# An attention stage whose output projection moves from the start of the next head group to the end of its own

## The chip, the cores and the metric

The kernel runs on one core of a Trainium2 chip. The time is that of one launch in microseconds (us). Five engines have queues of their own, each executed in order: TensorE (PE: matmuls, with its weight loads as a second row, PEld), VectorE (DVE), ScalarE (ACT), GpSimd (POOL) and SyncE (SP, which issues the transfers here). They meet through semaphores.

## The reference

A model of four layers on 1024 tokens (4 sequences of 256) of width 256, in float32. The change is in the attention of the last layer:

```python
h = rmsnorm(x, ln1_w)
q = (h @ wq).reshape(b, s, H, HD)          # H, HD = 16, 128; wk, wv alike
scores = jnp.einsum("bqhd,bkhd->bhqk", q, k) / np.sqrt(HD)
scores = jnp.where(causal, scores, -1e9)
attn = jax.nn.softmax(scores, axis=-1)
ao = jnp.einsum("bhqk,bkhd->bqhd", attn, v).reshape(b, s, H * HD) @ wo
x = x + ao
h = rmsnorm(x, ln2_w)                      # a mixture of 16 experts follows
```

## The kernel before

The last layer's attention runs over 8 groups of two heads (`GROUPS`), written out one after the other by `each_group`. A group is worked off in steps, and the list `PLAN` gives their order by name (`LAST_PLAN` for the last group). All four engines walk the same list in `body` and each does its own part of a step, so the list sets the order of every queue. With g the group and n the number in the name:

- **C4 to C11**: the group's projections, each a chunk of 512 columns in bank n % 2: V is C4 to C7 (L2436, twelve matmuls of 256 columns), Q and K of the second head C8 to C11 (L2445, six matmuls of 512). Weights and activations are split into a high and a low part (`WH`, `WL`, `XH`, `XL`), and a product is three matmuls. The bank is copied out by ACT for even n (L2213), by DVE for odd n (L2295). At C4, C6, C8 and C10 ACT also rounds a quarter of the next group's weights (`WH`, L2198), and POOL makes the low part (`WL`, L2170), which SP's next load of weights and D0 wait for.
- **D0 to D3**: C0 to C3 of the next group (Q and K of its first head), done in this one.
- **S0 to S7**: scores of a unit (head and sequence; units 0 to 3 are the first head), on PE at L2478 and L2479; then DVE reduces to the maximum (L2310) and scales it (`nm`, L2314); ACT takes the exponentials (L2230). S n waits until the reduction of S n-2 has left its bank.
- **N**: DVE's reciprocal of the sums and the scaling (`PN`, L2318, L2323). **T**: PE's transposition (L2486) and ACT's copy (`PT`, L2238). **A**: PE's product with V (L2497, L2499), ACT's copy `AH` (L2246) and DVE's rest `AL` (L2329).
- **O0 to O3**: the output projection of the *previous* group: a chunk of 512 columns over both heads, six matmuls (L2454) in bank n % 2; then DVE adds the bank to the residual `XC` (L2335). O0 waits for the last `AL`; O2 and O3 wait for the additions of O0 and O1; C4 and C5 for those of O2 and O3. The first group has no O.
- **W0 to W3** in `LAST_PLAN`: the last group's own output projection; M, Q, R, X are parts of the next norm.

Of the kernel before, what the change touches and what calls it, by code (L numbers as in the profile page):

```python
# [20 lines left out]
P = 128  # L21
# [3 lines left out]
W = 512  # L25
# [92 lines left out]
def chunk(t, j):  # L118

    return halves(t)[:, bass.ds(j * W, W)]  # L120
# [1606 lines left out]
def later(g):  # L1727

    return not isinstance(g, int) or g >= 1
# [3 lines left out]

PLAN = """S0 O0 S1 O1 N0 O2 S2 N1 O3 C4 S3 C5 T0 C6 T1 N2 C7 N3 A0 C8 T2 C9 C10 A1 A2 T3
    S4 S5 C11 N4 N5 A3 D0 S6 T4 S7 D1 N6 T5 N7 D2 A4 T6 A5 T7 D3 A6 A7""".split()

LAST_PLAN = """S0 O0 S1 O1 N0 O2 N1 O3 C4 C5 C6 T0 C7 T1 S2 A0 C8 S3 N2 A1 C9 N3 T2 C10 T3 A2 C11 A3
    S4 W0 S5 W1 N4 Q0 S6 N5 T4 M0 S7 N6 T5 A4 N7 T6 A5 R0 T7 A6 X0 A7 W2 W3""".split()


# [3 lines left out]
def is_last(g):  # L1750
    return isinstance(g, int) and g == GROUPS - 1
# [10 lines left out]
def unit(g, n):  # L1762

    return ((n // 2) % 2, 2 * (n // 4) + n % 2) if is_last(g) else (n // 4, n % 4)


def out_chunk(g, n):

    return (n % 2, n // 2) if is_last(g) else (n // 2, n % 2)


def steps_of(g):

    for step in LAST_PLAN if is_last(g) else PLAN:
        kind, n = step[0], int(step[1:])
        if kind == "D":
            yield "C", n, g + 1
        elif kind == "O":
            if later(g):
                yield "O", n, g - 1  # L1780
        else:
            yield kind, n, g

# [278 lines left out]
def layer3(nc, k, io):  # L2062

    scale = float(HD) ** -0.5
    with ExitStack() as ctx:
# [49 lines left out]
        evac = (evac0, evac1)  # L2115
# [167 lines left out]
        def _(v):  # L2283
# [9 lines left out]
            def evacuated(g, n):  # L2293
                if n % 2 == 1:
                    evacuate(v, g, n, lambda out, in_: v.tensor_copy(out, in_))  # L2295

            def body(g, u, r):
                for kind, n, to in steps_of(g):
                    s = n % 2
                    q = 8 * g + n  # L2300
                    free = later(g) or n >= 2
                    if kind == "C":
                        evacuated(to, n)
                    if kind == "S":
                        v.wait_ge(scores, q + 1)
                        if free:

                            v.wait_ge(normed, 2 * (q - 1))
                        for i, (a, b) in enumerate(((0, P), (P, 3 * P))):
                            v.tensor_tensor_reduce(EX[:, s, a:b], banks[2 + s][:, a:b], MASK[:, 2 * P - (b - a):],  # L2310
                                                   1.0, NEG, ALU.add, ALU.max,
                                                   accum_out=mx[:, s, i:i + 1]).then_inc(rowmax, 1)
                        v.wait_ge(rowmax, 2 * (q + 1))
                        v.tensor_scalar(nm[:, s], mx[:, s], -scale, None, ALU.mult).then_inc(negmax, 1)  # L2314
                    if kind == "N":

                        v.wait_ge(expd, 2 * (q + 1))
                        v.reciprocal(rr[:, s], rs[:, s]).then_inc(recd, 1)  # L2318
                        v.wait_ge(recd, q + 1)
                        if free:  # L2320
                            v.wait_ge(turned, q - 1)
                        for i, (a, b) in enumerate(((0, P), (P, 3 * P))):
                            v.tensor_scalar(PN[:, s, a:b], EX[:, s, a:b], rr[:, s, i:i + 1], None,  # L2323
                                            ALU.mult).then_inc(normed, 1)
                    if kind == "A":
                        v.wait_ge(ah, q + 1)
                        head, b = unit(g, n)
                        at = (head, slice(b * SEQ, (b + 1) * SEQ))
                        v.tensor_tensor(AL[:, at[0], at[1]], banks[6 + s][:, 0:SEQ], AH[:, at[0], at[1]].bitcast(F32),  # L2329
                                        ALU.subtract).then_inc(al, 1)  # L2330
                    if kind in "OW":
                        m, half = out_chunk(to, n)
                        j = 2 * m + half
                        v.wait_ge(wo, 4 * to + n + 1)
                        v.tensor_tensor(chunk(k.XC[:], j), chunk(k.XC[:], j), banks[n % 2][:], ALU.add).then_inc(added, 1)  # L2335
                    if kind == "M":
                        normb.means(v, 0)
                    if kind == "R":
                        normb.factors(v, 0)
                    if kind == "X":  # L2340

                        v.wait_ge(proj, 12 * GROUPS)
                        normb.normalise(v, 0)
                        normb.low(v, 0)
# [66 lines left out]
        def _(pe):  # L2411
# [46 lines left out]
            def body(g, u, r):  # L2458
                slot = 0 if u is None else (1 + u) % 2
                for kind, n, to in steps_of(g):  # L2460
                    s = n % 2
                    q = 8 * g + n
                    free = later(g) or n >= 2
                    if kind == "C":
                        project(to, slot if n >= 4 else 1 - slot, n)
                    if kind == "S":
                        head, b = unit(g, n)

                        for c in (8 * head + b // 2, 8 * head + 2 + b // 2):
                            at = made_at(g, c)  # L2470
                            pe.wait_ge(evac[at % 2], 6 * g + at // 2 + 1)
                        if free:

                            pe.wait_ge(rowmax, 2 * (q - 1))
                        at = b * SEQ
                        out = banks[2 + s]

                        pe.matmul(out[:, 0:P], Q[:, head, at:at + P], K[:, head, at:at + P], start=True, stop=True)  # L2478
                        pe.matmul(out[:, P:3 * P], Q[:, head, at + P:at + SEQ], K[:, head, at:at + SEQ],  # L2479
                                  start=True, stop=True).then_inc(scores, 1)  # L2480
                    if kind == "T":
                        pe.wait_ge(normed, 2 * (q + 1))
                        if free:
                            pe.wait_ge(pt, q - 1)
                        for i in range(3):
                            mm = pe.transpose(banks[4 + s][:, i * P:(i + 1) * P], PN[:, s, i * P:(i + 1) * P], k.IDF[:])  # L2486
                        mm.then_inc(turned, 1)
                    if kind == "A":
                        head, b = unit(g, n)

                        pe.wait_ge(pt, q + 1)
                        at = made_at(g, 4 + b)
                        pe.wait_ge(evac[at % 2], 6 * g + at // 2 + 1)
                        if free:
                            pe.wait_ge(al, q - 1)
                        out = banks[6 + s]
                        pe.matmul(out[:, 0:SEQ], V[:, 2 * b, head * HD:(head + 1) * HD], PT[:, s, 0:SEQ],  # L2497
                                  start=True, stop=False)
                        pe.matmul(out[:, P:SEQ], V[:, 2 * b + 1, head * HD:(head + 1) * HD], PT[:, s, SEQ:3 * P],  # L2499
                                  start=False, stop=True).then_inc(av, 1)  # L2500
                    if kind == "O":
                        if n == 0:
                            pe.wait_ge(al, 8 * to + 8)
                        if n < 2:

                            pe.wait_ge(evac[s], 6 * g + 2)
                        else:
                            pe.wait_ge(added, 4 * to + n - 1)
                        output(to, 1 - slot, n, (0, 1)).then_inc(wo, 1)
                    if kind == "W":  # L2510
                        if n < 2:

                            pe.wait_ge(al, 8 * g + 4)
                            pe.wait_ge(evac[s], 6 * g + 6)
                        else:

                            pe.wait_ge(al, 8 * g + 8)
                            pe.wait_ge(normb.xn, 2)
                        output(g, slot, n, (0, 1)).then_inc(wo, 1)
                    if kind == "M":  # L2520
                        pe.wait_ge(added, 4 * g + 2)
                        normb.add_up(pe, 0)
                    if kind == "X":
                        normb.spread_out(pe, 0)
# [139 lines left out]
```

## Time and profile before

| | us |
|---|---|
| median of 3 runs | 913.05 (911.63 to 916.0) |
| the profiled execution | 911.63 |
| its span in the profile | 909.9 |
| PE busy in the span | 771.2 (85%) |
| DVE, ACT, POOL busy | 575.4, 416.6, 237.5 |

The page gives each engine's busy time. Below, five more views are read: time windows (busy time of each engine in a stretch), timelines of one engine, and the chain, that is the work that ended last, followed back from the end. Times in a timeline count from the start of the span. A matmul's printed length includes its way through the array, so the next one often starts before it has ended; "x2" is two records of one instruction group merged. In brackets stands how long the engine had been idle and what released it. The attention's seven equal groups lie between about 381 and 628 us, each 36.07 us after the last.

### The profile page before, as it was taken

How to read it: one execution, taken by the hardware profiler on the slowest of the kernel's cores; microseconds unless marked ns; L12 is line 12 of the kernel's file. 1: busy time of each engine (PE TensorE's matmuls, PEld its weight loads, DVE VectorE, ACT ScalarE, POOL GpSimd, SP SyncE). 2: the span in 40 equal slices, each digit the busy share in tenths (PEclk: the TensorE clock that was granted, in tenths of full speed). 3: DMA queues.
4: the chain of work that ended last, by engine and by line, in shares of the span. 5: the costliest groups of instructions: out<-in, count | busy, mean ns of one | idle time of the engine just before them, and what ended most of it. 6: DMA issues, size and time to landing. Idle time of an engine off the chain costs nothing.

```text
span 909.9 us, 11223 instructions
## 1 busy us (share of the span) xinstructions
PE 771.2 (85%) x3633; PEld 581.4 (64%) x3633; DVE 575.4 (63%) x1269; ACT 416.6 (46%) x857; POOL 237.5 (26%) x245
## 2 busy tenths in 40 slices
PE   1986786986875446899999999999878899999997
PEld 0433454643543135788888888888767688888885
DVE  6998899889989894555756566556545233323323
ACT  6894212234414545564564555544435233333332
POOL 6310101401041520221021120120103345545554
PEclk9998898789786777799999999999999999999999
DMA  4000004824120002110110110101000532233421
GB/s 147 3 0 1 0 0 144 347 64 143 40 68 23 1 0 71 69 47 1 47 48 1 47 48 3 36 1 36 0 2 3 139 113 61 58 89 86 105 53 47
DMA packets 37230, 49.84 MB, mean 55 GB/s; under 512 B 18526, under 2 KB 29894, under 8 KB 35510
## 3 DMA queue, kind: packets, MB, share of 16 engines
q1 hardware_dynamic: 36118, 46.90, 16.6%
q0 software_dynamic: 768, 2.10, 0.7%
q8 instruction: 30, 0.49, 0.2%
q10 hardware_dynamic: 288, 0.14, 0.1%
q14 instruction: 26, 0.21, 0.1%
HBM read 42.99 MB, written 6.13 MB: 54 GB/s over the span
## 4 chain that ended last, share of the span: by engine, by line
PE 54%; DVE 2%; ACT 2%; DMA 1%; issue 1%; POOL 0%; SPq 0%; DVEq 0%; ACTq 0%
PE bank L1962 15%; PE bank L2445 10%; PE bank L1978 7%; PE bank L2454 5%; PE bank L2436 5%; PE bank L2497 3%; PE bank L2479 3%; PE bank L2486 2%; PE bank L2499 1%; PE bank L2478 1%; DMA RAW<-l_attn 1%; PE bank L1691 0%; DMA TW_l<-routed 0%; DVE AL L2329 0%; PE bank L1667 0%
## 5 line engine op out<-in xcount | busy, mean ns | idle before, releaser
L2017 DVE TENSOR_TENSOR B_l<-bank,TW_l 128x512 f32<-128x512 f32 (+1 forms) x50 | 34.3, 690 | 138.1 <-PE bank L1962 129.2
L2050 POOL TENSOR_TENSOR HL_l<-H_l,HH_l 128x512 fp32r<-128x512 f32 (+1 forms) x50 | 65.4, 1309 | 144.6 <-ACT HH_l L2028 144.6
L2170 POOL TENSOR_TENSOR WL<-RAW,WH 128x512 fp32r<-128x512 f32 x32 | 40.9, 1283 | 213.3 <-ACT WH L2198 213.3
L2230 ACT ACTIVATE EX<-EX,nm 128x128 f32<-128x128 f32 (+1 forms) x128 | 57.1, 447 | 66.7 <-DVE nm L2314 66.7
L1962 PE MATMUL bank<-XH,WH 128*128 128x512 f32 (+1 forms) x200 | 80.1, 401 | 3.1 <-ACT ROWW L2278 1.6
L1962 PE MATMUL bank<-XL,WH 128*128 128x512 f32 (+1 forms) x200 | 80.3, 402 | 0.0
L1962 PE MATMUL bank<-XH,WL 128*128 128x512 f32 (+1 forms) x200 | 80.1, 401 | 0.0
L2037 ACT ACTIVATE S_l<-bank 128x512 f32<-128x512 f32 (+1 forms) x50 | 29.7, 597 | 85.3 <-PE bank L1962 85.3
L155 POOL TENSOR_TENSOR WV<-EUK,V 128x512 f32<-128x512 f32 x16 | 23.7, 1487 | 150.5 <-DVE GAIN L244 115.7
L1945 POOL TENSOR_TENSOR WL<-RAW,WH 128x512 fp32r<-128x512 f32 x39 | 50.7, 1300 | 30.9 <-ACT WH L1939 30.9
L2445 PE MATMUL bank<-XH,WH 128*128 128x512 f32 x128 | 57.1, 446 | 1.3 <-DVE XL L1716 1.3
L2445 PE MATMUL bank<-XH,WL 128*128 128x512 f32 x128 | 51.2, 400 | 0.0
L2445 PE MATMUL bank<-XL,WH 128*128 128x512 f32 x128 | 51.1, 399 | 0.0
L2310 DVE CUSTOM_DVE_ANT_0 EX<-bank,MASK 128x128 f32<-128x128 f32 (+1 forms) x128 | 40.6, 355 | 14.8 <-PE bank L2479 12.5
L2028 ACT ACTIVATE HH_l<-H_l 128x512 fp32r<-128x512 f32 (+1 forms) x50 | 31.6, 632 | 40.3 <-PE bank L1978 34.4
L2329 DVE TENSOR_TENSOR AL<-bank,AH 128x256 fp32r<-128x256 f32 x64 | 26.4, 422 | 34.1 <-ACT AH L2246 34.1
L1962 PEld LDWEIGHTS bank<-XH,WH 128*128 128x128 f32 (+1 forms) x200 | 38.4, 192 | 13.2 <-ACT ROWW L2278 1.9
L474 ACT ACTIVATE MARK<-SC,THR 128x1536 bf16<-128x1536 bf16 (+1 forms) x30 | 43.1, 1509 | 5.0 <-PE bank L687 5.0
L1978 PE MATMUL bank<-HH_l,WH 128*128 128x512 f32 (+1 forms) x100 | 39.7, 397 | 5.4 <-POOL HL_l L2050 5.4
L1962 PEld LDWEIGHTS bank<-XH,WL 128*128 128x128 f32 (+1 forms) x200 | 38.2, 191 | 9.2
L1962 PEld LDWEIGHTS bank<-XL,WH 128*128 128x128 f32 (+1 forms) x200 | 37.9, 190 | 9.1
L239 DVE RECIPROCAL DF<-DF 128x512 f32<-128x512 f32 x12 | 40.1, 3345 | 0.1
(298 smaller groups left out, 2082.2 us busy)
## 6 DMA issues: line engine op xcount, KB each, us to landing
RAW<-l_attn SPq DMA_DIRECT2D x8, 1024.0 KB, 4.9
WE<-l_experts SPq DMA_DIRECT2D x1, 6144.0 KB, 22.7
RAW<-l_experts SPq DMA_DIRECT2D x9, 512.0 KB, 3.7
TW_l<-routed SPq DMA_DIRECT2D x16, 256.0 KB, 5.0
RAW<-l_w SPq DMA_DIRECT2D x3, 1024.0 KB
TW_l<-routed SPq DMA_DIRECT2D x14, 192.0 KB, 3.4
RAW<-l_experts SPq DMA_DIRECT2D x9, 256.0 KB, 4.3
sorted_x<-ZERO SPq DMA_DIRECT2D x1, 1920.0 KB, 8.1
```

The source lines that it names most:

```text
L239: v.reciprocal(k.DF[s][:], den).then_inc(k.g_rec, 1)
L474: act.activation(MARK[:, n % RING, 0:cols], SC[:, at:at + cols], ACT.Sign, bias=THR[:, i:i + 1]).then_inc(mark, 1)
L1945: pool.tensor_tensor(self.WL[:, i % 2, c], self.RAW[:, i % 2, c], self.WH[:, i % 2, c].bitcast(F32), ALU.subtract).then_inc(self.w_low, 1)
L1962: mm = pe.matmul(self.k.banks[2 * (q % 2) + o][0:rows], w[:, i % 2, at:at + rows], x[:, h, n * W:(n + 1) * W], start=(s == 0), stop=(s == ...
L1978: mm = pe.matmul(self.k.banks[4 + 2 * m + n][:], w[0:rows, i % 2, at:at + P], x[0:rows, q % 4], start=((i, f, s) == (0, 0, 0)), stop=(q >= ...
L2050: pool.tensor_tensor(self.HL[0:rows, q % 4], self.H[0:rows, q % 2], self.HH[0:rows, q % 4].bitcast(F32), ALU.subtract).then_inc(self.h_low, 1)
L2170: pool.tensor_tensor(WL[:, slot, c], RAW[:, slot, c], WH[:, slot, c].bitcast(F32), ALU.subtract).then_inc(w_low, 1)
L2230: act.activation(EX[:, s, a:b], EX[:, s, a:b], ACT.Exp, bias=nm[:, s, i:i + 1], scale=scale, accum_out=rs[:, s, i:i + 1]).then_inc(expd, 1)
L2310: v.tensor_tensor_reduce(EX[:, s, a:b], banks[2 + s][:, a:b], MASK[:, 2 * P - (b - a):], 1.0, NEG, ALU.add, ALU.max, accum_out=mx[:, s, i: ...
L2436: mm = pe.matmul(banks[s][:, (t % 2) * 2 * HD:(t % 2 + 1) * 2 * HD], x[:, h, t * P:(t + 1) * P], w[:, slot, at:at + 2 * HD], start=(i == 0 ...
L2445: mm = pe.matmul(banks[s][:], w[:, slot, at:at + HD], x[:, h, half * W:(half + 1) * W], start=(i == 0), stop=(i == len(passes) - 1))
L2454: mm = pe.matmul(banks[n % 2][:], w[:, slot, at:at + P], x[:, head, half * W:(half + 1) * W], start=(head == 0 and i == 0), stop=(head == ...
```

## The change

`PLAN` no longer has O steps. The output projection of a group is done within it: **P0** and **P1** are the first head's half (three matmuls) of the first two output chunks, into banks 0 and 1, with no signal at their end; **W0** and **W1** add the second head's half in the same banks and signal; **W2** and **W3** are whole chunks. P waits for `AL` of the first head and for the copies of D2 and D3; W0 waits for the last `AL`; W2 and W3 for the additions of W0 and W1. The C and S steps at a group's start are interleaved in another order, also in the first group. `LAST_PLAN` loses its O steps and is otherwise the same from T0 on.

```diff
-PLAN = """S0 O0 S1 O1 N0 O2 S2 N1 O3 C4 S3 C5 T0 C6 T1 N2 C7 N3 A0 C8 T2 C9 C10 A1 A2 T3
-    S4 S5 C11 N4 N5 A3 D0 S6 T4 S7 D1 N6 T5 N7 D2 A4 T6 A5 T7 D3 A6 A7""".split()
-LAST_PLAN = """S0 O0 S1 O1 N0 O2 N1 O3 C4 C5 C6 T0 C7 T1 S2 A0 C8 S3 N2 A1 C9 N3 T2 C10 T3 A2 C11 A3
+PLAN = """S0 C4 S1 N0 C5 C6 N1 T0 C7 S2 C8 T1 A0 N2 S3 C9 A1 T2 N3 C10 A2 T3 C11 A3
+    S4 D0 S5 N4 D1 S6 N5 T4 D2 S7 N6 T5 A4 D3 N7 T6 A5 P0 T7 A6 P1 A7 W0 W1 W2 W3""".split()
+LAST_PLAN = """S0 C4 S1 N0 C5 C6 N1 T0 C7 T1 S2 A0 C8 S3 N2 A1 C9 N3 T2 C10 T3 A2 C11 A3
     S4 W0 S5 W1 N4 Q0 S6 N5 T4 M0 S7 N6 T5 A4 N7 T6 A5 R0 T7 A6 X0 A7 W2 W3""".split()
...
-                    if kind in "OW":
-                        m, half = out_chunk(to, n)
+                    if kind == "W":
+                        m, half = out_chunk(g, n)
                         j = 2 * m + half
-                        v.wait_ge(wo, 4 * to + n + 1)
+                        v.wait_ge(wo, 4 * g + n + 1)
                         v.tensor_tensor(chunk(k.XC[:], j), chunk(k.XC[:], j), banks[n % 2][:], ALU.add).then_inc(added, 1)
...
-                    if kind == "O":
-                        if n == 0:
-                            pe.wait_ge(al, 8 * to + 8)
-                        if n < 2:
-
-                            pe.wait_ge(evac[s], 6 * g + 2)
-                        else:
-                            pe.wait_ge(added, 4 * to + n - 1)
-                        output(to, 1 - slot, n, (0, 1)).then_inc(wo, 1)
-                    if kind == "W":
+                    if kind == "P":
+
+                        pe.wait_ge(al, 8 * g + 4)
+                        pe.wait_ge(evac[s], 6 * g + 8)
+                        output(g, slot, n, (0,))
+                    if kind == "W" and is_last(g):
...
+                    elif kind == "W":
+                        if n == 0:
+
+                            pe.wait_ge(al, 8 * g + 8)
+                        if n >= 2:
+
+                            pe.wait_ge(added, 4 * g + n - 1)
+                        output(g, slot, n, (1,) if n < 2 else (0, 1)).then_inc(wo, 1)
```

In the changed file the same lines stand four lower in number (L2450 for L2454, L2325 for L2329). Three places show what moved.

PE at a group's end, before: A6, A7, then S0 of the next group and O0 (`PT,V` is A, `K,Q` is S, `AH,WH` and its like an output chunk).

```order
L2497 MATMUL bank<-PT,V 128x256
L2499 MATMUL bank<-PT,V 128x128
L2497 MATMUL bank<-PT,V 128x256
L2499 MATMUL bank<-PT,V 128x128
L2478 MATMUL bank<-K,Q 128x128
L2479 MATMUL bank<-K,Q 128x256
L2454 MATMUL bank<-AH,WH 128x512
L2454 MATMUL bank<-AL,WH 128x512
L2454 MATMUL bank<-AH,WL 128x512
```

PE at the same place in the changed kernel: T7, A6, P1, A7, and W0.

```order
L2482 MATMUL bank<-IDF,PN 128x128 x3
L2493 MATMUL bank<-PT,V 128x256
L2495 MATMUL bank<-PT,V 128x128
L2450 MATMUL bank<-AH,WH 128x512
L2450 MATMUL bank<-AL,WH 128x512
L2450 MATMUL bank<-AH,WL 128x512
L2493 MATMUL bank<-PT,V 128x256
L2495 MATMUL bank<-PT,V 128x128
L2450 MATMUL bank<-AH,WH 128x512
L2450 MATMUL bank<-AL,WH 128x512
```

S0 no longer stands between A7 and the first matmuls that need A7's result; three matmuls of P1 stand ahead of A7.

DVE from S7's scaling to the group's end, before: D1's copy, N6, N7, then the AL of A4 and A5, D3's copy, the AL of A6 and A7.

```order
L2314 TENSOR_SCALAR nm<-mx 128x2
L2295 COPY Q<-bank 128x512
L2318 RECIPROCAL rr<-rs 128x2
L2323 TENSOR_SCALAR PN<-EX,rr 128x128
L2323 TENSOR_SCALAR PN<-EX,rr 128x256
L2318 RECIPROCAL rr<-rs 128x2
L2323 TENSOR_SCALAR PN<-EX,rr 128x128
L2323 TENSOR_SCALAR PN<-EX,rr 128x256
L2329 TENSOR_TENSOR AL<-bank,AH 128x256 x2
L2295 COPY K<-bank 128x512
L2329 TENSOR_TENSOR AL<-bank,AH 128x256 x2
```

DVE over the same steps in the changed kernel: N6, A4's AL, D3's copy, N7, the other three AL, and the four additions.

```order
L2310 TENSOR_SCALAR nm<-mx 128x2
L2314 RECIPROCAL rr<-rs 128x2
L2319 TENSOR_SCALAR PN<-EX,rr 128x128
L2319 TENSOR_SCALAR PN<-EX,rr 128x256
L2325 TENSOR_TENSOR AL<-bank,AH 128x256
L2291 COPY K<-bank 128x512
L2314 RECIPROCAL rr<-rs 128x2
L2319 TENSOR_SCALAR PN<-EX,rr 128x128
L2319 TENSOR_SCALAR PN<-EX,rr 128x256
L2325 TENSOR_TENSOR AL<-bank,AH 128x256 x3
L2331 TENSOR_TENSOR XC<-XC,bank 128x512 x4
```

N7 moved behind the AL of A4 and behind D3's copy, and the additions came in at the end.

ACT from T1's copy to T3's, before: T1, A0, C8 with a weight split, T2, C10 with a split, A1 and A2, T3.

```order
L2238 ACTIVATE PT<-bank 128x384
L2246 ACTIVATE AH<-bank 128x256
L2213 ACTIVATE Q<-bank 128x512
L2198 ACTIVATE WH<-RAW 128x512
L2238 ACTIVATE PT<-bank 128x384
L2213 ACTIVATE K<-bank 128x512
L2198 ACTIVATE WH<-RAW 128x512
L2246 ACTIVATE AH<-bank 128x256 x2
L2238 ACTIVATE PT<-bank 128x384
```

ACT in the changed kernel from S2's exponentials to T2's copy: S2, C8 with its split, T1, A0, S3, A1, T2.

```order
L2226 ACTIVATE EX,rs<-EX,nm 128x128
L2226 ACTIVATE EX,rs<-EX,nm 128x256
L2209 ACTIVATE Q<-bank 128x512
L2194 ACTIVATE WH<-RAW 128x512
L2234 ACTIVATE PT<-bank 128x384
L2242 ACTIVATE AH<-bank 128x256
L2226 ACTIVATE EX,rs<-EX,nm 128x128
L2226 ACTIVATE EX,rs<-EX,nm 128x256
L2242 ACTIVATE AH<-bank 128x256
L2234 ACTIVATE PT<-bank 128x384
```

The exponentials of S2 and S3 moved in among these copies.

## Rows read from the trace of the kernel before

**Rows 1.** The page: busy time, share of the span and instructions of each engine.

```profile
PE 771.2 (85%) x3633; PEld 581.4 (64%) x3633; DVE 575.4 (63%) x1269; ACT 416.6 (46%) x857; POOL 237.5 (26%) x245
```

**Rows 2.** Time windows: stretch, its length, each engine's busy time (instructions), TensorE clock, DMA.

```profile
519.99:556.06 36.07, 35.79 (x208) 31.29 (x209) 22.10 (x83) 19.31 (x58) 5.14 (x4) 1.00 0.09 31
```

**Rows 3.** PE's timeline: start, length, engine, line, operation, [idle before <-releaser].

```profile
519.99 0.50 PE L2454 MATMUL bank<-AH,WH 128*128 128x512 f32 x1 [0.28 <-DVE AL L2329]
520.33 0.39 PE L2454 MATMUL bank<-AL,WH 128*128 128x512 f32 x1
...
554.97 0.39 PE L2478 MATMUL bank<-K,Q 128*128 128x128 f32 x2
...
556.06 0.50 PE L2454 MATMUL bank<-AH,WH 128*128 128x512 f32 x1 [0.28 <-DVE AL L2329]
```

**Rows 4.** The same for DVE and ACT: first output addition, last AL and AH of a group.

```profile
521.68 0.69 DVE L2335 TENSOR_TENSOR XC<-XC,bank 128x512 f32<-128x512 f32 x1 [0.98 <-PE bank L2454]
...
555.58 0.42 DVE L2329 TENSOR_TENSOR AL<-bank,AH 128x256 fp32r<-128x256 f32 x1 [0.23 <-ACT AH L2246]
...
555.17 0.38 ACT L2246 ACTIVATE AH<-bank 128x256 fp32r<-128x256 f32 x1 [0.27 <-PE bank L2499]
```

**Rows 5.** The chain in order of time: start, time on the chain, engine and line.

```profile
386.37 0.33 PE bank L2486 x3
386.70 1.43 PE bank L2436 x12
...
395.06 0.43 PE bank L2497 x2
395.49 0.22 PE bank L2499 x2
...
414.09 2.79 PE bank L2454 x12
```

**Rows 6.** Timelines of DVE and ACT: one unit's reduction, its exponentials, the next copy.

```profile
546.40 0.29 DVE L2310 CUSTOM_DVE_ANT_0 EX<-bank,MASK 128x128 f32<-128x128 f32 x1 [0.36 <-PE bank L2479]
...
547.28 0.40 ACT L2230 ACTIVATE EX<-EX,nm 128x128 f32<-128x128 f32 x1 [0.94 <-DVE nm L2314]
...
548.18 0.47 ACT L2238 ACTIVATE PT<-bank 128x384 f32<-128x384 f32 x1
```

**Rows 7.** Timelines of DVE and PE in the last group: AL, reciprocal, transposition.

```profile
648.33 0.42 DVE L2329 TENSOR_TENSOR AL<-bank,AH 128x256 fp32r<-128x256 f32 x1 [0.67 <-ACT AH L2246]
...
649.27 0.15 DVE L2318 RECIPROCAL rr<-rs 128x2 f32<-128x2 f32 x1
...
650.07 0.55 PE L2486 MATMUL bank<-IDF,PN 128*128 128x128 f32 x3 [0.40 <-DVE PN L2323]
```

**Rows 8.** ACT's timeline: a chunk's copy, a weight split, a copy of PT.

```profile
536.24 0.60 ACT L2213 ACTIVATE Q<-bank 128x512 f32<-128x512 f32 x1 [1.00 <-PE bank L2445]
536.73 0.62 ACT L2198 ACTIVATE WH<-RAW 128x512 fp32r<-128x512 f32 x1
537.25 0.48 ACT L2238 ACTIVATE PT<-bank 128x384 f32<-128x384 f32 x1
```

**Rows 9.** Timelines of POOL and DVE: a split, and the small scaling twice.

```profile
529.80 1.28 POOL L2170 TENSOR_TENSOR WL<-RAW,WH 128x512 fp32r<-128x512 f32 x1 [24.04 <-ACT WH L2198]
...
523.01 0.17 DVE L2314 TENSOR_SCALAR nm<-mx 128x2 f32<-128x2 f32 x1
...
529.94 1.17 DVE L2314 TENSOR_SCALAR nm<-mx 128x2 f32<-128x2 f32 x1
```

**Rows 10.** PE's timeline in the first group: second and third S.

```profile
380.96 0.39 PE L2478 MATMUL bank<-K,Q 128*128 128x128 f32 x2
...
381.96 0.46 PE L2478 MATMUL bank<-K,Q 128*128 128x128 f32 x2 [0.17 <-DVE mx L2310]
```

**Rows 11.** Time windows behind the last group's tail, columns as in rows 2.

```profile
670.00:673.00 3.00, 0.41 (x2) 0.37 (x3) 2.44 (x5) 1.50 (x3) 0.00 (x0) 1.00 0.00 0
673.00:676.00 3.00, 3.00 (x10) 2.35 (x9) 0.69 (x1) 0.00 (x0) 0.00 (x0) 0.62 0.00 0
```

More of the change, by code:

```diff
@@ L1777, in steps_of @@
             yield "C", n, g + 1
-        elif kind == "O":
-            if later(g):
-                yield "O", n, g - 1
         else:
```

## Prediction

> **Forecast: slower, 929.7 us against the median of 913.05 (+1.8%).** TensorE is already full in the stage that the change reorders; the change takes no work from it and loses fillers at the places where it must wait.
>
> **What bounds the kernel now.** I read first the page: TensorE (PE) is busy 771.2 us, 85% of the span, more than any other engine [rows 1]. Then the time windows of the stage that runs the plan: between two group ends PE is busy 35.79 of 36.07 us at full clock, while DVE has 22.10 and ACT 19.31; five groups in a row read like this one [rows 2]. Then PE's timeline at a group's end [rows 3], where its one wait sits. From there I count by hand-overs: a step ends when the next matmul could start. A7 hands over at 554.97 (S0 starts), S0 at 555.62, and the first output matmul starts at 556.06. A first matmul after a wait also takes 0.34 to its successor in place of 0.23 (519.99 to 520.33, where twelve matmuls without a wait take 2.79), so a wait costs PE 0.1 more than its gap. The boundary therefore costs 0.44 + 0.11 = 0.55 us, and the work of a group is 36.07 - 0.55 = 35.52. The pieces agree: eight Q/K chunks and four output chunks at 1.395 (12 matmuls take 2.79), four V chunks at 1.43, eight each of A (0.43 + 0.22), S (the same two sizes) and T (0.33) [rows 5]: 35.5.
>
> **What cannot change.** The matmuls of a group are the same ones. An output chunk of six is cut into three and three for two chunks, but 3 x 0.23 twice is 1.39 again. The evacuations, the additions and POOL's four splits per group are the same too. No DMA is added, and SP's loads wait on POOL's splits, which keep their places at C4 to C10. What is left of the sum is waits of PE. The four fillers O0 to O3 at a group's start go; P0 and P1 (0.70 each) come in behind A5 and A6, and W0 to W3 behind A7.
>
> **Cost of a hand-over.** From PE to ACT or DVE 0.20 (A7 to its copy, 554.97 to 555.17), the copy AH to AL 0.41, AL to PE 0.48, or 0.59 with the slow first matmul [rows 3, 4]. A reduction starts 0.88 before the exponentials that use it (546.40, 547.28), and these free ACT 0.90 later [rows 6]. Reciprocal to transposition is 0.80 (649.27, 650.07) [rows 7]. On ACT and DVE the next operation starts about 0.1 before the printed end of the last (a copy of 0.60, then 0.49 later the split of 0.62, then 0.52 later the next) [rows 8]; I take queues that way. So S to T takes at least 0.20 + 0.88 + 1.0 + 0.80 = 2.9 us. In the new plan the PE work between S and T is never under 4.1 us, which covers the chain alone; what counts is the queues, since DVE and ACT run in plan order too. I walked each T, A and C of the new plan against the queues of the three engines.
>
> **1. Boundary, +0.65 per group.** Before: A7, S0, O0. Now: A7, W0, with nothing between, and W0 needs A7's AL. That chain is 1.20 (554.97 to 556.06, and 0.11) [rows 3, 4]; S0 hid 0.65 of it.
>
> **2. W2, +0.35.** W2 writes W0's bank and waits for W0's addition: 0.20 to its start, 0.69 long, 0.05 back, so 0.94 after W0 [rows 3, 4]: O0 hands over at 521.48 (519.99 + 0.11 + 1.39), and its addition starts at 521.68. W1 is now only half a chunk, 0.70: a wait of 0.24, and 0.11. Before, O2 stood three steps behind O0. W3 has 1.4 us of W2 as cover, and C4 and C5 of the next group have W3 and S0: nothing.
>
> **3. C7, +0.26 (0 to 0.5).** Counting from S0's hand-over, PE runs C4 to 1.43, S1 2.08, C5 3.51, C6 4.94, T0 5.27. ACT takes the exponentials of S0 from 1.08, C4's copy from 1.98, its split from 2.47; POOL's split runs 3.17 to 4.45. On DVE N0's scaling would start at 3.22. In the profile a DVE operation of this kind, started 0.14 after POOL's, lasted 1.17 us, to POOL's end, where others take 0.17 [rows 9]. So N0 ends at 4.78, just ahead of T0, but C5's copy, behind it on DVE, runs 4.70 to 5.39, and C7 (same bank) starts 0.16 late, with 0.1 for the restart. If DVE is first by the 0.05 that part the two, nothing is lost; if the small operation before it is caught as well, about 0.5. The Trainium skill ("SBUF — State Buffer", Who interferes with whom) says that such a VectorE operation and a GpSimd one take the same port pair for their whole length, whoever comes first; the row agrees for POOL first. By the same rule, with DVE first POOL would be the one to wait and this term would be 0, 1.8 us less in the sum.
>
> **4. A2, +0.70.** The plan now has A0 ahead of N2 and S3, and T1, A0, N2, S3, A1, T2 close together, all behind C8's copy and split on ACT. With the shift of point 3, ACT starts S2's exponentials at 8.69; C8's copy follows at 9.59, its split (0.49 later) at 10.08, T1's PT (0.52 later) at 10.60 [rows 8], A0's AH at 11.00. AL runs on DVE at 11.41, N2 behind it (0.34) at 11.75, S3's reduction (0.65 later) at 12.40, its exponentials at 13.28, A1's AH at 14.18, T2's PT at 14.51, ready at 15.04. PE has reached A2 by 14.44 (C7 from 5.53: C7, S2, C8, T1, A0, S3, C9, A1, T2, C10 are 8.9). Wait 0.60, and 0.1. In the plan before, C9, C10 and A1 stand between T2 and A2; now only C10 does.
>
> **5. T7, +0.46.** From S4's hand-over PE reaches S7's end at 6.49 and T7 at 10.59. S7 passes DVE and has its exponentials on ACT from 7.57; T5's PT follows at 8.47, A4's AH at 8.84, its AL on DVE at 9.26; D3's copy stands behind that, and N7 behind D3's. That very queue, AL, copy, reciprocal, scaling, T, is in the last group: 648.33 to 650.07, 1.74 us, where PE waited 0.40 [rows 7]. It gives 11.00: wait 0.41, and 0.05 (T's restart is shorter). The other steps have 0.2 to 0.3 us of slack at A4 and A5, more elsewhere, so no wait.
>
> **Once only.** The first group had no O as cover: its third S waited for the first reduction, 381.96 where 381.61 was possible, 0.45 with the restart [rows 10]. C4 now fills that: -0.45. The last group loses its four O, but C4 to C6 stand in; it takes point 3 once, +0.26. Its own tail waits stay.
>
> **Sum.** 0.65 + 0.35 + 0.26 + 0.70 + 0.46 = 2.42 us, seven groups: 16.9; less 0.45, plus 0.26: 16.7. On the profiled execution (911.63 us) that is 928.3. That run was the lowest of three; the median is 1.4 us above it: **929.7**.
>
> **Rivals.**
> - *Only the direct waits.* The queues are looser than in my walk, and only points 1 and 2 remain: 7 x 1.00 - 0.45 = +6.6, 918.2 to 919.6. For it: points 3 to 5 rest on margins of 0.05 to 0.6 us. Against: the queue of point 5 is seen to make PE wait.
> - *Tighter queues.* Hand-overs some 0.3 us later would make A4 and A5 wait too, and lengthen 4 and 5: about 1.0 us more per group, 936.7.
> - *The clock.* PE now has gaps of about 1.1 and 0.2 us close together. After the gap of 2.6 us near the end of the last group the granted clock was 0.62 for three microseconds, 1.2 GHz for most of them [rows 11]; eight or nine matmuls took 0.43 in place of 0.23 there, 1.8 us. Once per group: +12.6, 942. Against: the gap there was twice as long.
> - *Faster.* A6 and A7 are now parted by P1. If A7's AH and AL were held up by those of A6 today, parting them would empty their queue. Should A7's AL then land before PE asks for it, the boundary wait would vanish altogether: 7 x 0.55 + 0.45 = -4.3, 908.7 on the median. It decides in favour of the change once the chain is under the PE work behind A7, and that is now none. Against: AH starts 0.20 after A7 already, and had nothing ahead of it [rows 4].
> - *Nothing to be seen.* The new waits only replace slack, within 0.5% (some 4.6 us, about what a measurement of this kernel can tell from no change).
>
> **How the numbers follow.** Forecast 0.57 (924 to 935), only direct waits 0.19, tighter queues 0.10, clock 0.07, nothing seen 0.04, faster 0.03. The range 918 to 937 takes in the first three, 0.86, and leaves out the clock and what is not slower. Slower 0.93, same 0.04, faster 0.03.
>
> **What would show it.** The distance between two W0 should be near 37.9 us in place of 36.07, with PE's busy time per group the same. PE should wait about 1.1 us at W0 for AL, 0.2 at W2 for XC, and have gaps at C7, A2 (for PT) and T7 (for PN). One DVE scaling per group should last over a microsecond beside POOL's first split. The first S stall of group 0 should be gone, and the clock stay at 1.00. If T7 and A2 are without gaps, points 4 and 5 are wrong; if the boundary gap is under 0.5, the whole reading is.

## The result and the profile after

| | before | changed |
|---|---|---|
| median us | 914.52 (4 runs, 911.63 to 917.62) | 930.65 (4 runs, 929.69 to 932.71) |
| profiled execution's span | 909.9 | 928.6 |

The ratio is 1.0177 (95% interval 1.0153 to 1.0200): slower, by 16.1 us on the medians. The forecast was 929.7, a ratio of 1.018.

The page of the changed kernel, busy time by engine:

```profile
PE 777.7 (84%) x3628; PEld 580.5 (63%) x3633; DVE 576.0 (62%) x1269; ACT 415.5 (45%) x857; POOL 237.6 (26%) x245
```

Against [rows 1], DVE, ACT and POOL have the same busy time to within 1.1 us: they do the same work. PE's row is discussed below.

The time windows of the changed kernel from one W0 to the next (columns as in [rows 2]), and of all seven groups:

```profile
531.21:569.71 38.50, 36.84 (x208) 31.18 (x209) 22.01 (x82) 19.10 (x58) 5.15 (x4) 1.00 0.09 29
...
382.00:645.00 263.00, 252.50 (x1435) 214.22 (x1435) 151.23 (x570) 133.86 (x406) 36.10 (x28) 1.00 0.08 27
```

The distance is 38.50 us where it was 36.07 [rows 2]: 2.43 more per group. The clock is 1.00 throughout.

The wait list of PE over the seven groups (each line: who waited for whom, then the us in total, how often, and the longest):

```profile
PE bank L2450 <- DVE AL L2325: 5.6, 6, 0.9
PE bank L2493 <- ACT PT L2234: 2.4, 7, 0.4
PE bank L2482 <- DVE PN L2319: 1.9, 7, 0.3
```

The window ends just ahead of the seventh wait for AL. Three kinds of wait, once per group each: W0 for `AL`, A2 for `PT`, T7 for `PN`. A short gap hides in the printed length of the matmul before it, so two more appear only in the starts. PE's timeline of the changed kernel, one group from W0 on:

```profile
531.21 0.50 PE L2450 MATMUL bank<-AH,WH 128*128 128x512 f32 x1 [0.93 <-DVE AL L2325]
531.54 0.40 PE L2450 MATMUL bank<-AL,WH 128*128 128x512 f32 x1
...
532.48 0.40 PE L2450 MATMUL bank<-AH,WL 128*128 128x512 f32 x1
532.96 0.50 PE L2450 MATMUL bank<-AH,WH 128*128 128x512 f32 x1
533.29 0.39 PE L2450 MATMUL bank<-AL,WH 128*128 128x512 f32 x1
...
541.42 0.49 PE L2482 MATMUL bank<-IDF,PN 128*128 128x128 f32 x3
541.94 0.39 PE L2432 MATMUL bank<-WH,XH 128*128 128x256 f32 x1
542.16 0.27 PE L2432 MATMUL bank<-WH,XL 128*128 128x256 f32 x1
...
550.70 0.40 PE L2441 MATMUL bank<-XH,WL 128*128 128x512 f32 x1
551.44 0.70 PE L2493 MATMUL bank<-PT,V 128*128 128x256 f32 x2 [0.35 <-ACT PT L2234]
551.98 0.38 PE L2495 MATMUL bank<-PT,V 128*128 128x128 f32 x2
...
565.56 0.40 PE L2450 MATMUL bank<-AH,WL 128*128 128x512 f32 x1
566.23 0.55 PE L2482 MATMUL bank<-IDF,PN 128*128 128x128 f32 x3 [0.27 <-DVE PN L2319]
566.61 0.60 PE L2493 MATMUL bank<-PT,V 128*128 128x256 f32 x2
...
567.96 0.59 PE L2493 MATMUL bank<-PT,V 128*128 128x256 f32 x2
...
569.71 0.50 PE L2450 MATMUL bank<-AH,WH 128*128 128x512 f32 x1 [0.93 <-DVE AL L2325]
```

Read by hand-overs (a matmul of 512 columns hands over after 0.23, an A after 0.65, a T after 0.33, and the first after a wait 0.05 to 0.1 later):

| place | from, to | cost | forecast |
|---|---|---|---|
| W0 | A7's end 568.61, W0 569.71 + 0.11 | 1.21, was 0.55: +0.66 | +0.65 |
| W2 | W1's end 532.71, W2 532.96 + 0.10 | 0.35 | 0.35 |
| C7 | T0's start 541.42 to C7's second 542.16; 0.45 without a gap | 0.29 | 0.26 |
| A2 | C10's end 550.93, A2 551.44 + 0.11 | 0.62 | 0.70 |
| T7 | P0's end 565.79, T7 566.23 + 0.05 | 0.49 | 0.46 |
| sum | | 2.41 | 2.42 |

The wait list names what released W0, A2 and T7. For W2 and C7 it names nothing. W2 started as the first of these two output additions on DVE ended, 0.69 after 532.22:

```profile
532.22 1.39 DVE L2331 TENSOR_TENSOR XC<-XC,bank 128x512 f32<-128x512 f32 x2 [1.06 <-PE bank L2450]
```

The sum leaves 0.02 of the 2.43 open. From the first group's S0 (380.31 before, 381.84 after) to the last group's S2 (641.51 and 659.95) the stage grew by 16.9 us: seven times 2.43, less the first group's stall, plus C7's gap in the last group. The remaining 1.8 us of the two spans' difference lie outside: 1.53 in the layers ahead, which the change doesn't touch, and 0.2 behind.

### The profile page after: what moved, and what is told of

The parts are those of the page before. It is cut to its first block, busy times and chain, and to the rows that moved or that the text cites. A ratio compares the mean times of both kernels' runs of the same rounds, so it can differ in the third digit from the quotient of the medians.

```text
span 928.6 us, 11225 instructions
## 1 busy us (share of the span) xinstructions
PE 777.7 (84%) x3628; PEld 580.5 (63%) x3633; DVE 576.0 (62%) x1269; ACT 415.5 (45%) x857; POOL 237.6 (26%) x245
## 4 chain that ended last, share of the span: by engine, by line
PE 47%; DVE 6%; ACT 4%; issue 2%; DMA 1%; POOL 0%; DVEq 0%; SPq 0%; ACTq 0%
PE bank L1958 15%; PE bank L1974 7%; PE bank L2441 6%; PE bank L2432 5%; PE bank L2450 4%; PE bank L2475 3%; PE bank L2493 2%; PE bank L2482 2%; PE bank L2474 1%; DVE EX L2306 1%; ACT EX L2226 1%; PE bank L2495 1%; DVE PN L2319 1%; ACT AH L2242 1%; ACT PT L2234 1%
## 5 line engine op out<-in xcount | busy, mean ns | idle before, releaser
L2325 DVE TENSOR_TENSOR AL<-bank,AH 128x256 fp32r<-128x256 f32 x64 | 27.1, 424 | 60.6 <-ACT AH L2242 60.6
L2441 PE MATMUL bank<-XH,WH 128*128 128x512 f32 x128 | 59.3, 463 | 1.3 <-DVE XL L1716 1.3
L2319 DVE TENSOR_SCALAR PN<-EX,rr 128x128 f32<-128x128 f32 (+1 forms) x128 | 43.3, 381 | 2.3
```

The costliest lines, as they stand in the source:

```text
L2441: mm = pe.matmul(banks[s][:], w[:, slot, at:at + HD], x[:, h, half * W:(half + 1) * W], start=(i == 0), stop=(i == len(passes) - 1))
```

## The experiments

What had to be told apart is whether each gap is the queue that the prediction named or something that merely stands at the same place. Five runs edit the changed kernel at one place each, one puts four of the edits together, and three work on the kernel before. "Distance" is that from one first output matmul to the same one of the next group in the trace. I judge the single edits by it, since those runs were timed once, and the layers ahead of the stage alone moved its start between 380.3 and 384.6 us from one profile to another.

**P1 behind A7** (on the boundary term).

```diff
-    ... T6 A5 P0 T7 A6 P1 A7 W0 W1 W2 W3
+    ... T6 A5 P0 T7 A6 A7 P1 W0 W1 W2 W3
```

> The changed kernel with P1 moved behind A7 in PLAN (T7 A6 A7 P1 W0). The distance from one W0 to the next was 38.50 us. If the boundary wait is the chain A7, AH, AL (1.21 us from A7's hand-over to W0's effective start), three matmuls of P1 cover 0.70 of it: the gap before W0 falls from 1.10 to about 0.4. In exchange A7 stands directly behind A6: T7's PT is ready 0.53 + 0.49 + 0.04 = 1.06 us after T7's start, T7 and A6 take about 1.03, so A7 waits about 0.05, with 0.1 for the restart. Distance 37.9 to 38.0, the whole kernel 3.5 to 4.2 us shorter than the changed one. Rival: the gap is a fixed cost of switching to output matmuls, or AL is held by something else; then the distance stays at 38.5 or rises.

PE's timeline at the group's end, P1 being the three L2450 rows ahead of the wait:

```profile
564.93 0.70 PE L2493 MATMUL bank<-PT,V 128*128 128x256 f32 x2
565.46 0.38 PE L2495 MATMUL bank<-PT,V 128*128 128x128 f32 x2
565.60 0.48 PE L2450 MATMUL bank<-AH,WH 128*128 128x512 f32 x1
565.92 0.39 PE L2450 MATMUL bank<-AL,WH 128*128 128x512 f32 x1
566.15 0.40 PE L2450 MATMUL bank<-AH,WL 128*128 128x512 f32 x1
566.78 0.50 PE L2450 MATMUL bank<-AH,WH 128*128 128x512 f32 x1 [0.23 <-DVE AL L2325]
```

Distance 37.97 (528.81 to 566.78). The gap before W0 fell from 1.10 to 0.40 (566.38 to 566.78): exactly P1's 0.70. In exchange A7 now waits a little, 0.17 with its restart: its first piece takes 0.53 to the second in place of 0.43. The boundary term is the bare chain A7, AH, AL. One launch took 926.72 us.

**O0 ahead of S0 in the kernel before** (the same term from the other side).

```diff
-PLAN = """S0 O0 S1 O1 N0 O2 S2 ...
+PLAN = """O0 S0 S1 O1 N0 O2 S2 ...
-LAST_PLAN = """S0 O0 S1 O1 N0 O2 N1 ...
+LAST_PLAN = """O0 S0 S1 O1 N0 O2 N1 ...
```

> The kernel before with O0 ahead of S0 at a group's start, in both lists; nothing else moves. This takes away the one filler (0.65 us) between A7 and the first output matmul. If the boundary term is the bare chain, the gap before O0 grows by 0.65 and the distance between two O0 from 36.07 to 36.72 us, 4.6 us in the kernel. Rival: PE finds the time back further on, because S0 is then the only thing moved and the softmax chains have slack; then the distance stays near 36.1.

PE's timeline, one O0 and that of the next group:

```profile
526.12 0.50 PE L2454 MATMUL bank<-AH,WH 128*128 128x512 f32 x1 [0.93 <-DVE AL L2329]
...
562.84 0.50 PE L2454 MATMUL bank<-AH,WH 128*128 128x512 f32 x1 [0.93 <-DVE AL L2329]
```

The distance is 36.72, and the printed wait of 0.28 [rows 3] is 0.93, the value of the changed kernel. Moving one filler of 0.65 us costs 0.65 us per group; nothing was found back. One launch took 922.85 against a median of 913.49 before on this chip, which is 9.4 us where 4.6 were expected. The two traces differ by 11.2 us: 4.5 in the stage, as expected, 4.2 ahead of it (S0 of the first group at 384.56, before at 380.31) and 2.5 behind it, where the clock fell (told in the last section).

**W1 whole, no P1** (on W2's wait).

```diff
-    ... A5 P0 T7 A6 P1 A7 W0 ...
+    ... A5 P0 T7 A6 A7 W0 ...
...
-    ...                 output(g, slot, n, (1,) if n < 2 else (0, 1)).then_inc(wo, 1)
+                        if n == 1:
+                            pe.wait_ge(evac[s], 6 * g + 8)
+                        output(g, slot, n, (1,) if n < 1 else (0, 1)).then_inc(wo, 1)
```

> The changed kernel without P1; W1 is a whole chunk of six matmuls (1.40 us) behind W0. PE's work is the same. If W2's wait (0.25 and 0.10) is W0's addition looking out from under half a chunk, 0.94 against 0.70, it vanishes. A7 then stands directly behind A6, as in p1_behind_a7, and waits for T7's PT, 0.15 there. The boundary chain stays bare, 1.21. Distance 38.50 - 0.35 + 0.15 = 38.3 us. Rival: W2 is held by DVE's queue or a fixed cost of changing the accumulating bank; then its gap stays and the distance is 38.65.

Distance 38.32 (530.29 to 568.61): W2's 0.35 gone, and A7's 0.17 come in. W2 follows W1 without a gap; W0's wait stays at 0.93 as printed. So W2's wait comes from W0's addition, which takes longer than the half chunk that ran meanwhile. One launch took 930.50 us.

**The first weight split at C5** (on C7's gap and POOL).

```diff
-    ...             if kind == "C" and n in (4, 6, 8, 10) and not is_last(g):
-    ...                 split_high(act, g + 1, ..., n // 2 - 2)
+                    if kind == "C" and n in (5, 6, 8, 10) and not is_last(g):
+                        split_high(act, g + 1, ..., (5, 6, 8, 10).index(n))
```

> The changed kernel with ACT's first weight split of a group done at step C5 in place of C4, that is behind S1's exponentials, so POOL's first low part starts about 1.6 us later. If POOL holds up N0's scaling (1.56 us for a pair that otherwise takes 0.55), the pair goes back to about 0.55, C5's copy starts about 1 us earlier, C7 starts without a gap (0.29 us now): distance between two W0 38.2, the kernel about 2 us shorter than the changed one. N1 may be caught in its place, which has over 3 us of slack. Rival: C5's copy is late only because it stands behind N0 in the queue, whatever POOL does; then C7's gap and the distance of 38.50 stay.

First the changed kernel's timelines of DVE and POOL, then those of this run:

```profile
539.73 1.56 DVE L2319 TENSOR_SCALAR PN<-EX,rr 128x128 f32<-128x128 f32 x2
541.21 0.68 DVE L2291 COPY V<-bank 128x512 f32<-128x512 f32 x1
...
539.66 1.29 POOL L2166 TENSOR_TENSOR WL<-RAW,WH 128x512 fp32r<-128x512 f32 x1 [24.39 <-ACT WH L2194]
```

```profile
540.94 0.55 DVE L2319 TENSOR_SCALAR PN<-EX,rr 128x128 f32<-128x128 f32 x2
541.43 0.69 DVE L2291 COPY V<-bank 128x512 f32<-128x512 f32 x1
542.04 0.15 DVE L2314 RECIPROCAL rr<-rs 128x2 f32<-128x2 f32 x1
542.23 0.55 DVE L2319 TENSOR_SCALAR PN<-EX,rr 128x128 f32<-128x128 f32 x2
...
542.46 2.88 POOL L2166 TENSOR_TENSOR WL<-RAW,WH 128x512 fp32r<-128x512 f32 x2 [25.99 <-ACT WH L2194]
```

With POOL's split out of the way N0's pair takes 0.55 in place of 1.56, C5's copy starts 0.5 after N0 began and not 1.5, C7's gap is gone (from T0's start at 542.67 to C7's second matmul at 543.12 it takes 0.45 again), and the distance is 38.20 on average (38.17 to 38.23). It was POOL and not the place in the queue. The launch took 932.61 us all the same, where 2 us less than the changed kernel was expected. Against that kernel's trace the stage gave 2.1 us, but it began 2.4 us later (384.26), and 2.0 us were lost behind it, again with a lower clock.

**N7 ahead of D3** (on T7).

```diff
-    ... N6 T5 A4 D3 N7 T6 A5 P0 ...
+    ... N6 T5 A4 N7 D3 T6 A5 P0 ...
```

> The changed kernel with N7 ahead of D3 in PLAN. Nothing changes on PE, ACT and POOL; on DVE the reciprocal and scaling of N7 change places with D3's copy. If T7's wait (0.44 and 0.05 for the restart) comes from standing behind that copy (0.59), it vanishes; P1, which needs the copy, comes 1.1 us later than it can be ready. Distance 38.0, kernel 3.4 us shorter than the changed one. Rival: N7 waits for S7's exponentials, so that the place in DVE's queue is of no account; then T7's gap of 0.44 and the distance of 38.50 stay.

T7's wait is missing from PE's list, and the distance is 37.99 on average (415.95 to 643.87 in six groups). Only the order of two operations on DVE was changed, and it is worth 0.51 us of PE's time per group. One launch took 927.59 us.

**Splits at C4, C6, C10 and C11** (on A2).

```diff
-    ...             if kind == "C" and n in (4, 6, 8, 10) and not is_last(g):
+                    if kind == "C" and n in (4, 6, 10, 11) and not is_last(g):
```

> The changed kernel with ACT's splits at C4, C6, C10 and C11 in place of C4, C6, C8 and C10: one split (0.52 us of ACT's queue) leaves the chain between S2's exponentials and T2's PT. If A2's wait (0.62 with its restart) is that chain of queues, it falls to about 0.1. The last split then reaches POOL about 1.1 us later, and D0, which needs POOL's last low part, may wait 0.3 to 0.4. Distance 38.2 to 38.4, A2's gap in the wait list nearly gone. Rival: A2 waits for something else in the chain (N2 on DVE, or S3's reduction that could start no earlier); then A2's gap stays above 0.3.

PE's timeline, A2 first, then D0:

```profile
551.82 0.69 PE L2493 MATMUL bank<-PT,V 128*128 128x256 f32 x2
552.34 0.38 PE L2495 MATMUL bank<-PT,V 128*128 128x128 f32 x2
...
555.20 0.60 PE L2475 MATMUL bank<-K,Q 128*128 128x256 f32 x2
555.79 0.50 PE L2441 MATMUL bank<-XH,WH 128*128 128x512 f32 x1
```

A2 waits hardly at all (C10 handed over at 551.81; 0.10 remains as the restart), and D0 waits about 0.26 with its restart for POOL's last split. Distance 38.22, so 0.52 won and 0.26 given back. A2's wait was ACT's queue, one split too long. One launch took 932.41 us, although the stage was 2 us shorter; as with the split at C5, the trace shows it lost again outside: 2.0 ahead of the stage and 2.0 behind it.

**The edits together.** The changed kernel with P1 behind A7, N7 ahead of D3, and the splits at C5, C6, C10 and C11.

> The changed kernel with the four edits together: P1 behind A7, N7 ahead of D3, ACT's splits at C5, C6, C10 and C11. If the five terms are separate waits of one queue, the gains add up: 38.50 - 0.53 - 0.51 - 0.28 - 0.26 = 36.9 us from one W0 to the next, 11 us less than the changed kernel, 919.5. It still lacks S0's cover at the boundary (about 0.3 with the restart), W2's wait (0.35), A7's (0.15) and D0's (0.26), so it stays some 0.9 per group above the kernel before. Rival: a wait taken away only uncovers the next one; then the distance stays above 37.3.

The distance is 36.96 (413.77 to 635.53 in six groups) where 36.9 was expected; the one wait left in PE's list over the groups is W0's, 0.23 as printed. From S0 of the first group to S2 of the last the stage takes 267.3 us, 10.8 less than in the changed kernel. The terms are additive: no wait removed uncovered another. But the kernel's median is 923.11 (923.04 to 925.2), a ratio of 1.0118 to before (1.0090 to 1.0145), and not the 919.5 that I expected. The stage gave what it should, and some 4 us were lost behind it. In these some 4 us the clock was lower, told in the last section.

**S1 ahead of O0, in the kernel before.** If two S cover the chain of 1.21, the old boundary wait of 0.55 can go too.

```diff
-PLAN = """S0 O0 S1 O1 N0 O2 S2 ...
+PLAN = """S0 S1 O0 O1 N0 O2 S2 ...
-LAST_PLAN = """S0 O0 S1 O1 N0 O2 N1 ...
+LAST_PLAN = """S0 S1 O0 O1 N0 O2 N1 ...
```

> The kernel before with S1 ahead of O0 at a group's start, in both lists (S0 S1 O0 O1). Two S (1.30 us) then stand between A7 and O0, against a chain of 1.21: the gap of 0.44 and its restart of 0.11 should vanish. Distance 35.5 in place of 36.07, seven boundaries: 3.9 us, a ratio of 0.996 to the kernel before. Rival: S1's reduction now stands ahead of O0's addition on DVE, and O2 or N0 comes late in exchange; then the distance stays at 36.0 or above, with a new gap at O2, S2 or T0.

PE's timeline at a boundary, the two S and O0, and O0 one group later:

```profile
556.88 0.39 PE L2478 MATMUL bank<-K,Q 128*128 128x128 f32 x2
...
557.54 0.38 PE L2478 MATMUL bank<-K,Q 128*128 128x128 f32 x2
...
558.01 0.58 PE L2454 MATMUL bank<-AH,WH 128*128 128x512 f32 x1
...
593.52 0.58 PE L2454 MATMUL bank<-AH,WH 128*128 128x512 f32 x1
```

Distance 35.51, and no wait of PE in the list from 386.5 to 641 us. Median 909.93 in 12 runs, against 913.49 in 23 runs of the kernel before: a ratio of 0.9965 (0.9949 to 0.9982): 3.6 us, where 3.9 were expected. The gain is small, but clear of the noise.

**S5 ahead of W0 as well.**

```diff
-    S4 W0 S5 W1 N4 Q0 ...
+    S4 S5 W0 W1 N4 Q0 ...
```

> As s1_ahead_of_o0, and in the last group's list S5 also ahead of W0 (S4 S5 W0 W1), where the profile of before has the same gap of 0.28 us behind A3. The same reasoning gives 0.4 us more, 4.3 in all, a ratio of 0.995. Rival: the tail there is bound by W1's addition and the norm's squares behind it; then this adds nothing to the run beside it.

W0's gap in the last group is gone, and T4, just behind, comes 0.54 us earlier counted from S2. Yet the median is 911.57 in 12 runs, a ratio of 0.9983 (0.9969 to 0.9997), where 0.995 was expected. The two intervals overlap, so it is not certain that this is slower than the run beside it; a further gain is not seen. As with the edits together, the clock fell behind the stage. It did so not only in the trace: the mean clock of the 12 launches lies between 0.916 and 0.923, that of the run beside it between 0.921 and 0.934.

## Why the prediction was right, and where it was not

- **What bounds.** PE was full and everything that the change did to it was waiting: confirmed by the windows, and by seven single edits, each of which brought the distance to within 0.05 us of what was expected or inside the expected range.
- **Boundary, W2, C7, A2, T7.** Each gap stands where it was put, with the sizes in the table above. That the operation named was the cause is shown by an edit for each. The largest error is A2's, 0.70 where 0.62 was measured: my walk let ACT's queue pass work on up to 0.1 later than it does (from A1's AH to T2's PT 0.33, where the trace has 550.65 to 550.91).
- **C7's margin.** The scaling started 0.07 behind POOL's split where I had 0.05, and on the same side. This was luck as much as method: a tenth of a microsecond the other way and the term would have been zero. The range had that in it.
- **Once only.** The first group's stall is gone, the last group's C7 has the gap; both were as forecast, within 0.1.
- **The sum.** 16.7 forecast for the kernel; the stage grew by 16.9, and the medians differ by 16.1.
- **What missed.** In the list of what would show it, the distance stood as "near 37.9". That contradicts the prediction's own sum, 36.07 + 2.42 = 38.49, and the measured 38.50 is the sum's. (37.9 comes out if 2.42 is added to the 35.52 without waits; but the boundary's 0.65 is counted on top of the old 0.55.) "PE's busy time per group the same" is wrong as well: it is 36.84 where it was 35.79. A printed matmul ends some 0.2 after the next could start, and with a gap behind it that tail counts as busy. So part of each gap is booked as work, here 1.05 us of the 2.43. The gap that the printed wait gives (0.93) is smaller than the lost time (1.21) for the same reason and for the restart. Of the later expectations those on the distance held, and some on the kernel's time did not: the split at C5 (2 us shorter expected, not seen), O0 ahead of S0, the edits together (919.5, measured 923.11) and S5 ahead of W0 (0.995, measured 0.9983). None of them had counted on what changes outside the stage, the clock above all.
- **The rivals.** "Only the direct waits" falls with points 3 to 5, each shown by its own edit. "Tighter queues" falls: neither A4 nor A5 waits. "Faster" falls: AH still started 0.20 behind A7, and its chain stood bare. "The clock" falls for this change: 1.00 through all seven groups, with a gap of 1.1 and one of 0.25 close together in each. It did fall behind the stage, in other variants most of all. "Nothing to be seen" falls with 1.8% and its interval.

## What to carry to other kernels

When one engine is full, a plan's worth is the sum of its gaps. Each can be priced beforehand from three or four hand-over times and a walk through the in-order queues, and the engines that are only half to two thirds busy decide it through their order, not through their load. A result that a whole chain of engines must return (here 1.2 us) needs that much independent work behind the matmul that starts it. Count the gap by start times, since busy time hides part of it; and judge such edits by the period in the trace as well as by the end-to-end time, which other stages blur.

## What the runs showed of the hardware that was not expected

**The clock behind the stage.** Several variants won less than their stage did. In them the granted clock halved in the last group's sparse tail, at steps where the kernel before and the changed one kept it. (In those two it fell only later, behind a wait of 2.6 us; [rows 11] has it for the kernel before.) The same four steps (M0, S7's two matmul pairs, T5), first in the changed kernel, then with the edits together:

```profile
678.47 1.92 PE L1667 MATMUL bank<-ONES,SQ 128*128 128x1 f32 x16
680.25 0.47 PE L2474 MATMUL bank<-K,Q 128*128 128x128 f32 x2
680.55 0.60 PE L2475 MATMUL bank<-K,Q 128*128 128x256 f32 x2
680.99 0.49 PE L2482 MATMUL bank<-IDF,PN 128*128 128x128 f32 x3
```

```profile
667.26 2.59 PE L1667 MATMUL bank<-ONES,SQ 128*128 128x1 f32 x16
669.72 0.78 PE L2474 MATMUL bank<-K,Q 128*128 128x128 f32 x2
670.28 1.06 PE L2475 MATMUL bank<-K,Q 128*128 128x256 f32 x2
671.13 0.85 PE L2482 MATMUL bank<-IDF,PN 128*128 128x128 f32 x3
```

The windows of that stretch in the run with the edits together, and from the first expert matmul on, 232 us long, first in the changed kernel and then in this one:

```profile
670.00:674.00 4.00, 4.00 (x15) 3.36 (x15) 1.55 (x10) 1.69 (x7) 0.00 (x0) 0.50 0.01 2
```

```profile
696.10:928.10 232.00, 220.29 (x964) 177.75 (x964) 77.63 (x148) 87.79 (x147) 110.56 (x86) 0.99 0.28 74
```

```profile
687.40:919.40 232.00, 222.54 (x964) 179.52 (x964) 77.18 (x148) 87.61 (x147) 110.54 (x86) 0.97 0.27 72
```

A mean of 0.50 is the lower level, 1.2 GHz. From the last group's S2 to the first expert matmul the run with the edits together took 2.5 us more than the changed kernel (38.60 against 36.12), and 1.5 us more from there to the end: the 4.0 us that its stage had won and the kernel did not show. Only the first part sets it apart. The second is much the same in all nine variants: 233.9 to 234.3 us from the first expert matmul on, where the changed kernel took 232.5 and the kernel before 232.0. And three of them (P1 behind A7, N7 ahead of D3, S1 ahead of O0) took only 34.9 us for the first part, with the clock at 1.00 throughout.

At these steps, from the sums of squares (M0) and S7 on, the clock halved in six of the eleven traces: the edits together, S5 ahead of W0, W1 whole, both moved splits, and O0 ahead of S0. It stayed at 1.00 in the kernel before, the changed one, P1 behind A7, N7 ahead of D3, and S1 ahead of O0. With S5 ahead of W0, S2 to that norm's second part (L1691) took 28.1 us where the run beside it took 26.6. The windows at these steps with O0 ahead of S0, then with S1 ahead of O0:

```profile
670.00:674.00 4.00, 4.00 (x21) 3.34 (x21) 1.60 (x10) 2.12 (x9) 0.00 (x0) 0.68 0.01 2
```

```profile
662.00:666.00 4.00, 3.20 (x20) 2.57 (x20) 2.03 (x11) 2.02 (x8) 0.00 (x0) 1.00 0.00 2
```

What triggers it was not found. The tail's instructions are the same in the changed kernel and in the edits together; only what ran ahead of them differs. How full the stage was doesn't decide it: the fullest one (S1 ahead of O0, no wait) kept the clock, and one with a printed wait of 0.93 in every group (O0 ahead of S0) lost it. With one trace per variant the cause is open.

**The port between DVE and POOL works both ways.** In the run with the split at C5, N1's scaling had begun 0.23 before POOL's split, and now it was POOL that took longer, while the scaling took its usual 0.55. The 2.88 shown is from the start of the first split to the end of the second, with a short wait for ACT between them, so it overstates the effect. The longest single split was 1.467 us there and 1.299 in the changed kernel, 0.17 more. That agrees in its direction with the rule that the prediction weighed from the Trainium skill ("SBUF — State Buffer", Who interferes with whom): whoever comes first holds the pair. One order cost PE 0.29 us per group, the other nothing, since nobody waited for POOL.
